# Writing out the first two steps of a pipelined two-layer transformer: two units' products ahead of the rest of the conditioning

**Profiler page.** One profiled execution on the slowest core, in us unless ns is written; L12 is line 12 of the kernel. 1 busy time (PEld: TensorE's weight loads), 2 busy tenths in 40 slices (PEclk: granted clock), 3 DMA queues, 4 the chain that ended last, 5 costly groups with the idle time before them and its releaser, 6 DMA issues.

```text
span 890.9 us, 14885 instructions
## 1 busy us (share of the span) xinstructions
PE 715.8 (80%) x5592; PEld 599.7 (67%) x5592; DVE 445.9 (50%) x950; ACT 414.3 (46%) x799; POOL 286.2 (32%) x299
## 2 busy tenths in 40 slices
PE   3768677888898888588796778398998979797967
PEld 2638365878787877577675657377776767676767
DVE  4242355364645454466753556357466565745240
ACT  1212354454545454545363464363654645464622
POOL 4112023232323234433231342542424234322343
PEclk9956576899989999799998798699897979899999
DMA  6356533333343343504122341040212213030100
GB/s 178 86 119 196 111 77 71 80 83 80 82 103 65 100 79 91 124 5 118 23 81 72 103 132 40 12 110 14 80 56 72 63 36 87 1 104 18 42 16 18
DMA packets 110602, 67.47 MB, mean 76 GB/s; under 512 B 41594, under 2 KB 108394, under 8 KB 110532
## 3 DMA queue, kind: packets, MB, share of 16 engines
q1 hardware_dynamic: 109764, 66.27, 29.0%
q10 hardware_dynamic: 768, 0.26, 0.1%
HBM read 30.27 MB, written 7.11 MB: 42 GB/s over the span
## 4 chain that ended last, share of the span: by engine, by line
PE 61%; DVE 14%; SPq 6%; issue 6%; ACT 5%; POOL 4%; DMA 3%; ACTq 1%; POOLq 0%; DVEq 0%
PE ps L1331 11%; PE ps L1313 10%; PE ps L1144 10%; PE ps L1164 4%; DVE mx L904 4%; PE ps L1296 3%; PE ps L1093 3%; PE ps L1266 3%; PE ps L1227 3%; PE ps L1112 2%; PE ps L1219 2%; DVE rt L885 2%; SPq L333 2%; PE ps L1258 2%; DMA stack<-nm 2%
## 5 line engine op out<-in xcount | busy, mean ns | idle before, releaser
L1313 PE MATMUL ps<-hs,w 128*128 128x256 f32 (+1 forms) x1008 | 153.6, 300 | 13.1 <-issue 12.7
L462 POOL TENSOR_TENSOR g_lo<-g_y,g_hi 128x768 fp32r<-128x768 f32 x48 | 87.8, 1830 | 224.9 <-ACT g_hi L641 224.9
L1313 PEld LDWEIGHTS ps<-hs,w 128*128 128x128 f32 (+1 forms) x1008 | 132.3, 197 | 25.9 <-issue 15.1
L1331 PE MATMUL ps<-w,g_hi 128*128 128x288 f32 x576 | 136.0, 321 | 0.1
L617 ACT ACTIVATE prob<-ps 128x512 f32<-128x512 f32 x192 | 104.1, 596 | 58.6 <-PE ps L1258 33.0
L636 ACT ACTIVATE g_y<-ps 128x256 f32<-128x256 f32 x144 | 55.4, 384 | 157.8 <-PE ps L1313 154.2
L904 DVE TENSOR_REDUCE mx<-ps 128x2 f32<-128x512 f32 x128 | 83.2, 690 | 48.6 <-PE ps L1227 48.6
L1331 PEld LDWEIGHTS ps<-w,g_hi 128*128 128x128 f32 x576 | 102.5, 206 | 4.7 <-POOL g_lo L462 0.3
L1331 PE MATMUL ps<-w,g_lo 128*128 128x288 f32 x288 | 92.2, 320 | 0.0
L1144 PE MATMUL ps<-wqkv,hs 128*128 128x288 f32 (+1 forms) x448 | 73.3, 306 | 6.9 <-DVE wqkv L774 6.9
L565 ACT ACTIVATE y<-ps,mod 128x256 f32<-128x256 f32 (+1 forms) x96 | 46.9, 564 | 56.2 <-PE ps L1112 56.2
(11 more groups left out here) (132 smaller groups left out, 1193.7 us busy)
## 6 DMA issues: line engine op xcount, KB each, us to landing
stack<-qk_h SPq DMA_DIRECT2D x128, 126.0 KB
stack<-qk_l SPq DMA_DIRECT2D x64, 126.0 KB
w_raw<-in_w SPq DMA_DIRECT2D x6, 576.0 KB, 5.7
w_raw<-in_w SPq DMA_DIRECT2D x6, 432.0 KB, 4.8
xp<-in_x SPq DMA_DIRECT2D x16, 144.0 KB, 3.2
ada_w<-in_ada_w SPq DMA_DIRECT2D x8, 288.0 KB
stack<-qk_h SPq DMA_DIRECT2D x128, 18.0 KB
v_scratch<-qk_row SPq DMA_DIRECT2D x16, 144.0 KB, 2.7
```

The costliest lines, as they stand in the source:

```text
L462: pool.tensor_tensor(g_lo[:, 3 * j:3 * j + 3, :], g_y[:, (u + j) % 2, :, :], g_hi[:, 3 * j:3 * j + 3, :].bitcast(F32), ALU.subtract).then_ ...
L1313: ins = pe.matmul(ps[:, (W0, W1)[m % 2], 0:TOK], w1[0:rows, b, m * P:(m + 1) * P], hs[0:rows, 1, a, :], start=(n == 0), stop=(n == len(PAS ...
L1331: ins = pe.matmul(ps[:, (W0, W1)[t], 0:D], g[:, m, t * P:(t + 1) * P], w2[:, w, m, :], start=False, stop=(n == 26))
```

**Old kernel.**

| what | value |
|---|---|
| median of 3 executions | 891.8 us (891.6 to 894.26) |
| the profiled execution | 893.15 us, its span 890.9 us |
| TensorE matmuls, busy | 715.8 us (80% of the span) |
| VectorE, ScalarE, GpSimd, busy | 445.9, 414.3, 286.2 us |
| mean granted TensorE clock | 0.877 |
| chain that ended last | TensorE 61%, VectorE 14%, SyncE's queue 6% |

**Computes.**

```python
def layer0(x, c):            # layer 1: RMS norms, q and k normalised, tanh on the gates, tanh GELU
    ada = silu(c) @ ada_w + ada_b
    shift_a, scale_a, gate_a, shift_m, scale_m, gate_m = split(ada, 6, axis=1)
    h = layernorm(x) * (1 + scale_a[:, None]) + shift_a[:, None]
    q, k, v = heads(h @ qkv_w + qkv_b)
    att = softmax(q * 18 ** -0.5 @ k.T) @ v
    x = x + gate_a[:, None] * (att @ proj_w + proj_b)
    h = layernorm(x) * (1 + scale_m[:, None]) + shift_m[:, None]
    return x + gate_m[:, None] * (gelu(h @ fc1_w + fc1_b) @ fc2_w + fc2_b)
x = layer1(layer0(x, cond), cond)
```

**Modification.** The pipeline's steps -2 and -1 are no longer taken from `step` but written out ahead of it on every engine, in another order. Units 0 and 1 are normalised and multiplied first, directly behind layer 0's attention conditioning; layer 0's MLP conditioning and gates come behind unit 1's products; layer 1's conditioning is cut in three, one part ahead of step 0 and two within it. The fc1 weights are split at the end of step 0 (before: step -1), the fc2 weights at the end of step 1 (before: step 0), with the tanh of layer 1's gates. Layer 1's conditioning weights and the fc1 weights are loaded from ScalarE's queue (before: SyncE's), and the gate rows lie in other buffers. The diff, cut to its core:

```diff
         @block.sync
             def step(n):
-                if n == -2:
-                    load_wproj(0)
...
-                if n == -2:
-                    load_ada(1, 0)
-                    load_ada(1, 1)
-                    load_w1(0)
-                    store_gates(0)
-                if n == -1:
+                if n == 0:
                     sp.wait_ge(ada_ps, 6)
                     load_w2(0)
+                if n == 1:
                     store_gates(1)
-                    sp.wait_ge(gates_out, 32)
...
+            stack_rows(0, 0)
+            stack_rows(0, 1)
+            stack_tail(0)
+            load_xp(2)
+            v_to_groups(0)
+            load_wproj(0)
+            stack_rows(1, 0)
+            stack_rows(1, 1)
+            stack_tail(1)
+            v_to_groups(1)
+            store_gates(0)
+            sp.wait_ge(gates_out, 16)
+            for n in range(0, NU + 2):
                 step(n)
...
         @block.gpsimd
+            norm_scale(0, 0)
             blocks_low(wqkv_raw, wqkv, 0, wq_hi, wq_lo)
-            for n in range(-2, NU + 2):
+            h_lo(0, 0)
+            norm_scale(1, 0)
+            h_lo(1, 0)
+            blocks_low(wproj_raw, wproj, 0, wp_hi, wp_lo)
+            for n in range(0, NU + 2):
...
         @block.scalar
-                if n == -1:
+                if n == 0:
                     blocks_high(w1_raw, w1, 0, w1_in, W_DMAS, w1_hi, 3, F)
+                if n == 1:
                     act.wait_ge(rows_set, 4)
                     act.activation(ada_rows[1], ada_rows[1], ACT.Tanh).then_inc(tanh_done, 1)
-                if n == 0:
                     w2_high(0)
...
+            rest_high(wqkv_raw, 0, QKW, 0)
+            modulate(0, 0)
+            rest_high(wqkv_raw, QKW, 3 * D, 1)
+            for part in range(3):
+                qk_high(0, part)
+            modulate(1, 0)
+            for t in range(NT):
+                values_out(0, t)
+            load_ada(1, 0)
+            load_ada(1, 1)
+            load_w1(0)
+            for part in range(3):
+                qk_high(1, part)
+            for t in range(NT):
+                values_out(1, t)
+            order_q(0, 0)
+            order_q(0, 1)
+            negate_max(0)
+            max_rows(0)
+            act.wait_ge(b2_chain, 2)
+            blocks_high(wproj_raw, wproj, 0, wp_in, WP_DMAS, wp_hi, 2, D)
...
         @block.tensor
             def step(n):
                 chunk(3)
+                if n == 0:
+                    condition(1, 1)
...
                 chunk(5)
+                if n == 0:
+                    condition_gates(1)
...
-                if n == -2:
-                    condition(0, 1)
-                if n == -1:
-                    condition(1, 0)
-                    condition(1, 1)
             pe.wait_ge(const_in, 16 * 4)
-            pe.wait_ge(gain_chain, 7)
             condition(0, 0)
-            for n in range(-2, NU + 2):
+            transpose_z(0, 0)
...
+            for i in range(5):
+                qk_block(0, i)
+            transpose_z(1, 0)
+            pe.wait_ge(wr_done, 2)
+            for t in range(NT):
+                values(0, t)
...
+            for i in range(5):
+                qk_block(1, i)
+            for t in range(NT):
+                values(1, t)
+            condition(0, 1)
+            condition_gates(0)
+            for k in range(4):
+                max_scores(0, k)
+            transpose_max(0)
+            condition(1, 0)
+            for n in range(0, NU + 2):
                 step(n)
```

More of the change, by code:

```diff
@@ L163, in build @@
         ada_w = (ada_w0, ada_w1)
-        ada_rows = (o_row[0:NB, :, :].rearrange("p a d -> p (a d)")[:, 0:2 * D], res[0:NB, :, :].rearrange("p a d -> p (a d)"))
+        ada_rows = (res[0:NB, :, :], qk_row[0:NB, :, D:QKW])
         pool_set = sem("pool_set")
@@ L293, in store_gates @@
                 wait(sp, tanh_done, layer)
-                sp.dma_start(gates_dram[layer].rearrange("b g d -> b (g d)"), ada_rows[layer]).then_inc(gates_out, 16)
+                sp.dma_start(gates_dram[layer], ada_rows[layer]).then_inc(gates_out, 16)
             def stack_rows(u, side):
@@ L354, in v_to_groups @@
                              v_dram[par].rearrange("(j g) (h d) -> h j g d", j=8, h=H)).then_inc(v_in[par], 16)
[L356 to L371, removed]
             def step(n):
@@ L385, in step @@
                     load_xp(R + 1)
-                if n == -2:
-                    load_wproj(0)
                 if is_unit(S):
+                    if S == NB:
+                        sp.wait_ge(gates_out, 32)
                     load_gate_a(S)
@@ L410, in step @@
                     load_w1(1)
-                if n == -2:
-                    load_ada(1, 0)
-                    load_ada(1, 1)
-                    load_w1(0)
-                    store_gates(0)
-                if n == -1:
+                if n == 0:
                     sp.wait_ge(ada_ps, 6)
                     load_w2(0)
+                if n == 1:
                     store_gates(1)
-                    sp.wait_ge(gates_out, 32)
-            for n in range(-2, NU + 2):
+            for half in range(NT):
+                sp.dma_start(xp[:, half, :], A["x"][0, P * half:P * half + P, :].rearrange("(j r) d -> r j d", r=H)).then_inc(xp_in, 16)
+            sp.dma_start(c_t[:, :, :], A["c_t"]).then_inc(c_in, 16)
+            for tile, name in ((ident, "ident"), (mask_w, "mask_w"), (gains, "gains"), (apart, "apart")):
+                sp.dma_start(tile[...], A[name]).then_inc(const_in, 16)
+            load_ada(0, 0)
+            load_wqkv(0)
+            load_ada(0, 1)
+            load_xp(1)
+            for layer in range(2):
+                sp.dma_start(b2_raw[:, layer * D:(layer + 1) * D], A[f"b2{layer}"][0:2, :]).then_inc(bias_in, 16)
+            sp.wait_ge(set_up, 3)
+            for half in range(2):
+                for side in range(2):
+                    sp.dma_start(stack[64 * half + KDATA:64 * half + KMAX, 0, side, :].rearrange("p (h t) -> p h t", t=P).bitcast(F32),
+                                 apart_r[:, side, :].unsqueeze(1).to_broadcast([8, H, P]).bitcast(F32)).then_inc(fill_in, 16)
+                sp.dma_start(stack[64 * half + KMAX:64 * half + KSUM, 0, 1, :].rearrange("p (h t) -> p h t", t=P).bitcast(F32),
+                             ones_r[0:1, :].unsqueeze(1).to_broadcast([1, H, P]).bitcast(F32)).then_inc(fill_in, 16)
+            stack_rows(0, 0)
[11 more added lines that the diff above has]
+            for n in range(0, NU + 2):
                 step(n)
@@ L518, in step @@
                     qk_norm(R, 1)
-                if n == -2:
-                    blocks_low(wproj_raw, wproj, 0, wp_hi, wp_lo)
-                if n == -1:
+                if n == 0:
                     blocks_low(w1_raw, w1, 0, w1_hi, w1_lo)
-                if n == 0:
+                if n == 1:
                     for c in range(3):
@@ L538, in _, with load_ada, load_w1, rest_high @@
         def _(act):
+            def load_ada(layer, part):
+                to, w, b, done = ada_w[layer], A[f"ada_w{layer}"], A[f"ada_b{layer}"], ada_in[layer][part]
+                kinds = slice(2 * part, 2 * part + 2)
+                by_kind = lambda ap: ap.rearrange("p (k c) -> p k c", k=4)[:, kinds, 0:D]
+                for i in range(3):
+                    rows = P if i < 2 else REM
+                    act.dma_start(by_kind(to[0:rows, i, 0:4 * D]), by_kind(w[0:rows, i, 0:4 * ADA_KIND])).then_inc(done, 16)
+                act.dma_start(by_kind(to[REM:REM + 1, 2, 0:4 * D]), by_kind(b[0:1, 0:4 * ADA_KIND])).then_inc(done, 16)
+                if part == 1:
+                    act.dma_start(to[:, 0:2, 4 * D:COND], w[:, 0:2, 4 * ADA_KIND:ADA]).then_inc(done, 16)
+                    act.dma_start(to[0:REM, 2, 4 * D:COND], w[0:REM, 2, 4 * ADA_KIND:ADA]).then_inc(done, 16)
+                    act.dma_start(to[REM:REM + 1, 2, 4 * D:COND], b[0:1, 4 * ADA_KIND:ADA]).then_inc(done, 16)
+            def load_w1(layer):
+                for blk, slot in ((0, 3), (1, 4), (2, 2)):
+                    act.dma_start(w1_raw[:, slot, :], A[f"w1{layer}"][:, blk, :]).then_inc(w1_in, 16)
+            def rest_high(raw, c, end, tmp):
+                wait(act, wr_done, tmp)
+                act.activation(sq[0:KREM, 0:end - c].bitcast(F32R), raw[0:KREM, 2, c:end], ACT.Copy).then_inc(wt_done, 1)
             def blocks_high(raw, w, layer, w_in, dmas, hi, tmp, width):
@@ L543, in blocks_high @@
                 for c in range(0, width, QKW):
-                    end = min(c + QKW, width)
-                    wait(act, wr_done, tmp)
-                    act.activation(sq[0:KREM, 0:end - c].bitcast(F32R), raw[0:KREM, 2, c:end], ACT.Copy).then_inc(wt_done, 1)
+                    rest_high(raw, c, min(c + QKW, width), tmp)
                     tmp += 1
@@ L558, in modulate @@
                 wait(act, lo_done, q)
```

(152 more changed lines are left out.)

**Effect.** The kernel now needs 1.1% more time.

The changed kernel takes 903.97 us (899.82 to 906.34), the kernel before 892.73 us beside it: ratio 1.0113, 95% interval 1.0081 to 1.0145. It is slower by about 11 us; the profiled execution, the slowest of the four, has a span of 904.1 us against 890.9.

The account below looks back on a forecast made before the run. The prediction took no engine as the limit in the first 102 us, but one chain of TensorE products, conditioning and waits; -22 + 9 + 4 = -9 us gave 883 us, range 870 to 891, faster 0.85.

Parts of the forecast that it names:

- three terms of the sum: Start of step 0 22 us earlier, +9 us given back in step 0, +4 us for the second MLP weight's split.
- this conditioning in its sum: Behind unit 1's eviction: layer 0's second conditioning and gates, 13 us on the way to step 0's first exponentials.
- forecast 22 us earlier: Start of the kernel: step 0's first exponentials at about 80 us instead of 102.25, the term -22.
- unit 0's transfers land near 48 us: Start: unit 0's 24 stack transfers, begun at about 26 us, end near 46 and land near 48 us.
- forecast +9: Step 0: half of layer 1's conditioning (6.85 us) and its gates (6.16 us) now lie there, counted as +9 us.
- 4 of the 13 us vanish in idle time: Step 0: of the 13 us of moved conditioning and gates, 4 vanish because TensorE has idle time.
- The 3.55 idle us: Step 0: TensorE was idle 3.55 of 10 us in its first stretch, the ground for letting 4 us vanish.
- forecast +4: End of step 1: the second MLP weight's split moves there from step 0's end, right ahead of the first fc2, +4 us.
- The forecast's own rival: Step 0 held by unit 1's stack transfers, queued behind unit 0's and projection weights; kernel 897 us; slower given 0.08.

**Why the kernel became slower, and where the prediction failed.**

The forecast was 883 us; measured were 903.97 us against 892.73 before, a ratio of 1.0113 (1.0081 to 1.0145). The wrong side came from three terms of the sum. They are judged here by the difference between the two traces.

**The main cause.** Unit 1's q and k cannot be evicted before unit 0's 24 stack transfers have landed. Before the change TensorE did layer 0's MLP conditioning and gates (5.23 and 6.21 us, 37.87 to 49.2 us) while these were under way. The change puts the same products behind unit 1's, and TensorE is idle for 18.54 us ahead of them. With this conditioning alone put back into the wait, the kernel took 890.41 us (ratio to before 0.9991, 0.9962 to 1.0021): the whole loss is gone. Of the gain 11.9 us were there at step 0's first exponentials, and step 0 itself was 4.4 us shorter. TensorE executes its matmuls in the order of its list, so ready products behind a blocked one do not fill the hole. The Trainium skill says as much in "PSUM — Partial Sum Buffer", section "Engine vs sequencer instructions": matmuls start and complete in program order; the trace agrees, with 11.1 us of ready work standing behind 18.54 us of idle time.

The forecast had this conditioning in its sum, in series behind unit 1's eviction, at 13 us (measured: 11.05). What it gives up was priced; the error lies in the terms that follow.

**Start of step 0: forecast 22 us earlier, measured 9.3.** The step "unit 0's transfers land near 48 us and unit 1's eviction waits for that; behind it the rest of unit 1's products, the conditioning, the maxima, half of layer 1's conditioning: first exponentials at 80 us" failed in its sizes, the landing first.
- The transfers were to land near 48 us and landed at 54.95 us. The earlier start of the issuing (25.76 us) was right, but the change also puts the loads of layer 1's conditioning and the fc1 weights on ScalarE's queue at the same time, and the forecast had no term for them. With these loads alone issued after unit 1's evictions, the transfers had landed at 47.44 us, where the forecast had them, eviction began at 47.52 us and the kernel took 897.80 us (ratio 1.0057, 1.0024 to 1.0091); the transfer engines' busy share from 40 to 50 us fell from 0.91 to 0.24. The Trainium skill, "Trainium Kernel Development and Optimization", section "Key Constraints", states that transfers issued from several queues run on the same 16 engines and interleave, and that only issue time is saved; this pair of runs agrees.
- From the landing to the first exponentials the forecast had 32 us and the trace 38. The rest of unit 1's products took 6.0 us and not 4, the maxima 10.2 and not 8. Ahead of the maxima stood 2.7 us of waiting, in which VectorE made its copies, and ahead of the exponentials 1.1 us of scores; neither is in the sum. The conditioning took 2 us less than forecast. In the stretch of the maxima (74.72 to 84.74 us) the granted clock was 0.50, the level of 1.2 GHz, and eight products took 1.12 us; before the change they took 0.66 us from 70 to 75 us, at 0.93.

**Step 0: forecast +9, measured +12.5.** The step "4 of the 13 us vanish in idle time" failed. Windows from the first exponentials to the end of the maxima, before the change, after it, and with layer 0's conditioning back in the wait (us, busy us of TensorE, its weight loads, VectorE, ScalarE and GpSimd, granted clock, DMA):

```profile
102.25:126.22 23.97, 19.17 (x176) 15.60 (x176) 11.39 (x19) 11.30 (x22) 2.39 (x3) 0.71 0.31 77
92.98:129.41 36.43, 32.09 (x223) 23.09 (x224) 12.51 (x33) 11.55 (x22) 1.50 (x1) 0.64 0.31 64
81.12:113.14 32.02, 27.24 (x223) 20.92 (x224) 12.52 (x33) 11.55 (x22) 1.50 (x1) 0.77 0.35 76
```

TensorE's idle time in step 0 was 4.80 us before and 4.34 us after: it took up 0.5 us and not 4. The 3.55 idle us that the forecast counted on, in the window from 100 to 110 us, lie nearly all ahead of 103.38 us, in the wait for step 0's first exponentials, as TensorE's timeline of the kernel before shows:

```profile
103.38 1.12 PE L1258 MATMUL ps<-stack 63*128 63x128 f32 x8 [7.12 <-ACT prob L617]
```

What the products cost also changed with the clock. With layer 0's conditioning back in the wait the same work took 4.85 busy us less at a granted clock of 0.77 instead of 0.64, and step 0 grew by 8.05 us, less than the forecast's 9. Yet the products' move out of the start was still worth something: with all of layer 1's conditioning ahead of step 0 again (and the fc1 split ahead of it), step 0's maxima ended 6.2 us later than with the fc1 split alone moved. A chain of VectorE's copies, tanh and table load, behind which TensorE was idle for 5.84 us, leaves the path when the work is spread.

**Weight splits: forecast +4, measured +9.5.** The fc2 split was sized about right: +4.2 us between the first projection of step 1 and the first fc2 product, and with the split in the middle of step 1 an idle stretch of 5.48 us ahead of fc2 vanished (the kernel then took 901.74 us, a gain within the spread). The fc1 split had no term at all. The forecast let it take the fc2 split's old place unseen, but it is not the same work: the fc1 split has two VectorE pieces (1.66 and 2.34 us) that alternate with ScalarE's through one buffer and stand ahead of step 1's reciprocals. It cost 5.3 us; with it alone put ahead of step 0 the first projection of step 1 came 5.9 us earlier, and the kernel took 899.43 us (ratio 1.0097, 1.0053 to 1.0140: by itself not clear of the changed kernel's).

**The other way to the slow side.** The forecast's own rival, unit 1's stack transfers holding step 0, did not come about: they were issued from 75.29 to 95.14 us, and TensorE took unit 1's first maxima at 118.97 us without idle time ahead of them.

**The sum.** -9.3 + 12.5 + 5.3 + 4.2 = +12.7 us at the first fc2 product, +13.2 us in the span. With the conditioning, the fc1 split and the fc2 split moved together the kernel took 883.77 us (ratio 0.9902, 0.9872 to 0.9932). So the reordering gains 1% once its ready work stands in the waits and its conversions off the joints between steps; in the order given it does not. How much the loads on ScalarE's queue still cost once the wait is filled stays open: no run has both the conditioning in the wait and these loads behind.

**What to carry to other kernels.**

Before work is reordered, look up what each long wait of the old order was filled with: the new order must put something ready there, in that engine's own list, ahead of the blocked instruction. A conversion moved to the end of a step is priced by what the next step's first instructions need from the same engines, not by its busy time. A load moved to another queue is priced by the transfers that then run beside it.

**What the runs showed of the hardware.**

- The 24 stack transfers of one unit held the SyncE queue for 20.2 us before the change and 20.4 us with the loads on ScalarE's queue moved behind them, and had then landed at 47.44 us. With the loads beside them they had landed between 54.1 and 56.3 us in all six traces, although the first was issued about as early (25.76 us in the changed kernel, 25.83 with the loads moved). Whether the delay shows in the issuing or in the landing differs: the last transfer took 5.42 us to land in the changed kernel, 8.02 us with the conditioning back in the wait, and 1.92 us, as without the loads, with the fc1 split ahead of step 0, where a single earlier issue took 4.84 us. So the landing time of one transfer does not measure what the other queue costs:

```profile
47.57 8.02 DMA stack<-qk_h
52.16 1.92 DMA stack<-qk_h
```

- The granted clock was 0.50, the level of 1.2 GHz, from 105 to 112 us in the changed kernel; the gate products of layer 1 there took 6.21 us. With layer 0's conditioning back in the wait the same products took 4.09 us, with 0.77 granted from 93 to 98 us:

```profile
93.75 4.09 PE L1164 MATMUL ps<-ada_w,s_c 128*8 128x288 f32 x12
```

In the changed kernel TensorE had been idle for 18.54 us up to 56.52 us, and the granted clock was 0.50 from 65 to 115 us. With the wait filled it was at 0.97 from 95 to 113 us. So the conditioning in the wait gave back 4.4 us in step 0, beside the 11.9 us ahead of it. Why the clock rose earlier there is not shown.
